# Two lines moved in an attention loop: outputs of a pair of heads after scores and projection instead of before them

## The chip, the cores and the metric

The kernel runs on one core of a Trainium2 chip. The metric is the time of one execution in microseconds (us) on the device. The engines are named as in the profile: PE is TensorE (matmuls; PEld its weight loads), DVE is VectorE, ACT is ScalarE, POOL is GpSimd, and SP is SyncE, which here only issues DMAs. Each engine works off its own list of instructions in the order in which it is written, and waits on semaphores for the other engines.

## The reference, cut to what matters

Six residual blocks run one after the other on x of shape 4 x 512 x 256: a ternary feed-forward, the latent attention of the first layer, the feed-forward again, a mixture of experts, a plain attention, and the experts again. The change lies in the latent attention:

```python
q = (hidden_states @ Wq.T).reshape(b, s, NH, D_Q).transpose(0, 2, 1, 3)
...
scores = jnp.einsum('bhqd,bhkd->bhqk', q_full, k_full) * SCALE
scores = jnp.where(causal, scores, jnp.finfo(scores.dtype).min)
attn = jax.nn.softmax(scores.astype(jnp.float32), axis=-1).astype(v.dtype)
out = jnp.einsum('bhqk,bhkd->bhqd', attn, v)
out = out.transpose(0, 2, 1, 3).reshape(b, s, NH * D_V)
return out @ Wo.T
```

There are 4 batches of 512 rows and 16 heads, so 64 heads in all, and the softmax is causal.

## The kernel before, in words

The function `first` runs this layer as one loop of steps n, one head to a step, with the same step number on every engine. Every fp32 value that a matmul reads is split into a high and a low fp16 part, so each product is three matmuls.

For one head n, in the order of the data: `project` (PE into one of two PSUM banks `a_ps`, line 797; ACT writes the high part of `qT`, line 908; DVE the low part, line 1096) runs two steps ahead. `scores` (PE into `s_ps`, line 812, with the causal mask added by line 814) makes four causal pieces of 512, 384, 128 and 256 columns; `s_ps` is single, so the pieces of head n+1 wait for the exponentials of head n. `maxima` (DVE, line 1103) and `exps` (ACT, line 916, into `p`) follow piece by piece. At the next step `inverse` (DVE, line 1108) takes the reciprocals of the sums when all four exponentials are done; `scale_p` (POOL, lines 1396 and 1398) writes the high part of the normalised p, and `p_low` (DVE, line 1117) the low part, both into `p_hl`. SP then turns a pair of heads, 2m and 2m+1, by four DMA transposes (line 678) from `p_hl` into `pT_arena`; they are issued when `p_low` of the second head of the pair is done, at step 2m+2.

`outputs(m)` belongs to step n = 2m+4 (LAG is 4), so it comes at even steps only. PE waits until the transposes of pair m have landed, and runs 24 matmuls into the one bank `o_ps` (line 826); ACT copies the high part to `oT` (line 923), DVE the low part (line 1122). `add_output(m)` (PE, line 843) multiplies by the output weights at the odd step that follows.

Beside the heads, the steps carry side work at fixed step numbers, in the functions `early`, `late`, `sides` and `side_items`: the layer norms (DVE line 1157, POOL line 1376, ACT line 960), the feed-forward (PE line 750, DVE line 1187), routing, and from step 46 on two indirect DMAs per step issued by POOL (line 1419).

Nothing schedules the work but the order of the code in each engine's block. In a step, the order on DVE is `inverse(n-1)`, `early`, `outputs` (even steps), `maxima(n)`, `p_low(n-1)`, `project(n+2)`, `late`; on ACT `early`, `outputs`, `exps(n)`, `project(n+2)`, `late`; on PE `outputs`, `scores(n)`, `project(n+2)`, `add_output` (odd steps), side items. The loop has 94 steps, and heads run in the first 64.

Of the kernel before, what the change touches and what calls it, by code (L numbers as in the profile page):

```python
# [419 lines left out]
def first(nc, d, G, sem, sb, ps):  # L420
# [5 lines left out]
    N = B * H  # L426
    NP = N // 2
    LAG, TB, RO = 4, 2, 3
# [103 lines left out]
    with ExitStack() as c, nc.Block("first") as block:  # L532
# [66 lines left out]
        def bank(item):  # L599
            return a_ps[bank_no[item] % 2]  # L600
# [21 lines left out]
        def turned_part(n, j, part):  # L622

            flat = pT[n // 2 % TB]
            nth = 2 * (n % 2) + part
            at_, step = (nth * (j + 1) + j) * S + j * P, nth * S + P
            if nth == 0:
                return flat[:, at_:at_ + (TPB - j) * P]
            return flat[:, at_:at_ + (TPB - j) * step].rearrange("p (i s) -> p i s", s=step)[:, :, 0:P]
# [54 lines left out]
        def _(pe):  # L684
            def bank_free(item):
                if bank_no[item] >= 2:
                    pe.wait_ge(*released(banked[bank_no[item] - 2]))
# [99 lines left out]
            def project(n):  # L787
                b, h = divmod(n, H)
                bank_free(("Q", n))
                if b == 0:  # L790
                    pe.wait_ge(aq_out, h // HPB + 1)
                    pe.wait_ge(kv_done, 1)
                if h == 0:
                    pe.wait_ge(turn_out, 2 * turn_no[MID, b] + 2)
                for k in range(KD):
                    for a, x in ((0, 0), (0, 1), (1, 0)):
                        last = pe.matmul(bank(("Q", n))[:, :], q_w[:, k, a, h * P:(h + 1) * P], hT[b % 2][:, k, x, :],
                                         start=k + a + x == 0, stop=k * a == 1)
                last.then_inc(proj_mm, 1)

            def scores(n):
                b, par = n // H, n % 2
                pe.wait_ge(proj_done, n + 1)
                if n % H == 0:
                    pe.wait_ge(kt_out, b + 1)
                for i in order:
                    if n >= 1:
                        pe.wait_ge(exp_done, (n - 1) * PIECES + upto[i])
                    cols_ = (i + 1) * P
                    here = s_ps[:, Q_AT[i]:Q_AT[i] + cols_]  # L810
                    for e, (a, x) in enumerate(((0, 0), (0, 1), (1, 0))):
                        last = pe.matmul(here, qT[par][:, a, i * P:(i + 1) * P], kT[b % 2][:, x, 0:cols_], start=e == 0, stop=e == 2)  # L812
                        if e == 0:
                            pe.matmul(s_ps[:, Q_AT[i] + i * P:Q_AT[i] + cols_], G["ident_b"][:, :], G["mask_b"][:, :],
                                      start=False, stop=False)
                    last.then_inc(s_mm, 1)

            def outputs(m):
                b = m // (H // 2)
                pe.wait_ge(landed[m % TB], 16 * PIECES * (m // TB + 1))  # L820
                if m >= 1:
                    pe.wait_ge(o_done, m)
                for j in range(TPB):
                    for e, (a, x) in enumerate(((0, 0), (0, 1), (1, 0))):
                        for side in range(2):
                            last = pe.matmul(o_ps[side * 64:(side + 1) * 64, j * P:S], c_nat[b % 2][:, j, a, 0:LORA],  # L826
                                             turned_part(2 * m + side, j, x),
                                             start=j + e == 0, stop=j == TPB - 1 and e == 2)
                last.then_inc(o_mm, 1)

            def add_output(m):
                b, pair = divmod(m, H // 2)
                if pair == 0:
                    if b >= 1:
                        pe.wait_ge(y_done, b)
                    for half in range(2):
                        pe.matmul(y_ps[:, half * S:(half + 1) * S], G["blank_b"][:, 0:P], G["blank_b"][:, :], start=True, stop=False)
                if b == 0:
                    pe.wait_ge(av_out, pair // 2 + 1)
                pe.wait_ge(o_done, m + 1)  # L840
                for i in range(TPB):
                    for a, x in ((0, 0), (0, 1), (1, 0)):
                        last = pe.matmul(y_ps[:, i * D:(i + 1) * D], oT[m % RO][:, a, i * P:(i + 1) * P], vo_w[:, pair, x, :],
                                         start=False, stop=pair == H // 2 - 1 and i % 2 == 1 and a == 1)
                last.then_inc(y_mm, 1)
# [30 lines left out]
            def side(item):  # L876
                kind = item[0]
                if kind == "FY":
                    feed(item[1], item[2])
                elif kind == "turn":  # L880
                    turn(item)
                else:
                    {"AQ": absorb_q, "AV": absorb_vo, "FT": turn_tern, "CKV": latent, "KT": turn_keys, "Q": project,
                     "logits": logits, "counts": counts, "live": live}[kind](item[1])
# [5 lines left out]
            for item in opening[3:]:  # L890
                side(item)
            for n in range(END):
                if n % 2 == 0 and 0 <= n - LAG < N:
                    outputs((n - LAG) // 2)
                if n < N:
                    scores(n)
                if n + 2 < N:
                    project(n + 2)
                if n % 2 == 1 and 0 <= n - LAG - 1 < N:
                    add_output((n - LAG - 1) // 2)  # L900
                for item in side_items(n):
                    side(item)

        @block.scalar
        def _(act):
            def project(n):
                act.wait_ge(proj_mm, n + 1)
                act.activation(qT[n % 2][:, 0, :], bank(("Q", n))[:, :], ACT.Copy, scale=scale / W_SCALE).then_inc(proj_hi, 1)
# [10 lines left out]
            def outputs(m):  # L919
                act.wait_ge(o_mm, m + 1)  # L920
                if m >= RO:
                    act.wait_ge(y_mm, m - RO + 1)
                act.activation(oT[m % RO][:, 0, :], o_ps[:, :], ACT.Copy, scale=O_SCALE / P_SCALE).then_inc(o_hi, 1)
# [113 lines left out]
            def late(n):  # L1037
                for b in range(B):
                    a, r = n - base(b), n - H * b
                    if b:  # L1040
                        if a == -21:
                            normalise((IN, b))
                        if a == -12:
                            normalise((MID, b))
                        if a == -11:
                            high((MID, b))
                    if r == 22:
                        normalise((OUT, b))
                    if r == 31:
                        normalise((END_, b))  # L1050
                    if r == 32:
                        high((END_, b))
# [28 lines left out]
            keep_keys(0)  # L1081
            for n in range(END):
                early(n)
                if n % 2 == 0 and 0 <= n - LAG < N:
                    outputs((n - LAG) // 2)
                if n < N:
                    exps(n)
                if n + 2 < N:
                    project(n + 2)
                late(n)  # L1090

        @block.vector
        def _(dve):
            def project(n):
                dve.wait_ge(proj_hi, n + 1)
                dve.scalar_tensor_tensor(qT[n % 2][:, 1, :], bank(("Q", n))[:, :], scale / W_SCALE, qT[n % 2][:, 0, :],
                                         ALU.mult, ALU.subtract).then_inc(proj_done, 1)
# [22 lines left out]
            def outputs(m):  # L1120
                dve.wait_ge(o_hi, m + 1)
                dve.scalar_tensor_tensor(oT[m % RO][:, 1, :], o_ps[:, :], O_SCALE / P_SCALE, oT[m % RO][:, 0, :], ALU.mult,
                                         ALU.subtract).then_inc(o_done, 1)
# [227 lines left out]
            for n in range(END):  # L1351
                if 0 <= n - 1 < N:
                    inverse(n - 1)
                early(n)
                if n % 2 == 0 and 0 <= n - LAG < N:
                    outputs((n - LAG) // 2)
                if n < N:
                    maxima(n)
                p_low(n - 1, range(PIECES))
                if n + 2 < N:  # L1360
                    project(n + 2)
                if n % 2 == 1 and 0 <= n - LAG - 1 < N:
                    add((n - LAG - 1) // 2)
                late(n)
# [928 lines left out]
```

## Time and profile before

| what | value |
|---|---|
| median of 3 runs | 1565.73 us (1564.05 to 1572.04) |
| the profiled execution: its own time | 1559.13 us |
| its span | 1557.4 us |
| mean granted TensorE clock | 0.873 of full speed |
| busy share of the span: PE, DVE, ACT, POOL | 73%, 69%, 46%, 41% |
| scores of the first layer on PE: first to last start | 53.4 to 513.3 us |
| outputs of the first layer on PE: first to last start | 76.7 to 537.0 us |

How to read it: the shares are means over six blocks with different limits, so what a change in one loop is worth is read from that loop's stretch of the trace, about 75 to 540 us here. A row of the timeline gives start, duration, engine, line, operation, output and inputs, a count of merged instructions, and in brackets the idle time of the engine before it and what ended that. A row of the waits gives who waited for whom: total us, times, longest.

### The profile page before, as it was taken

How to read it: one execution, taken by the hardware profiler on the slowest of the kernel's cores; microseconds unless marked ns; L12 is line 12 of the kernel's file. 1: busy time of each engine (PE TensorE's matmuls, PEld its weight loads, DVE VectorE, ACT ScalarE, POOL GpSimd, SP SyncE). 2: the span in 40 equal slices, each digit the busy share in tenths (PEclk: the TensorE clock that was granted, in tenths of full speed). 3: DMA queues.
4: the chain of work that ended last, by engine and by line, in shares of the span. 5: the costliest groups of instructions: out<-in, count | busy, mean ns of one | idle time of the engine just before them, and what ended most of it. 6: DMA issues, size and time to landing. Idle time of an engine off the chain costs nothing. (4 is left out here: it accounts for less than half of the span.)

```text
span 1557.4 us, 28079 instructions
## 1 busy us (share of the span) xinstructions
PE 1138.2 (73%) x10132; PEld 796.2 (51%) x10132; DVE 1076.5 (69%) x2481; ACT 717.3 (46%) x1793; POOL 645.3 (41%) x915
## 2 busy tenths in 40 slices
PE   3887788788777524660699898989999999816540
PEld 2554455555444324660366565667666666616540
DVE  5587787888768445652689876887887778536635
ACT  3555455564544225540565544554545455325520
POOL 2244344454765601773232322335554532104770
PEclk8999889999879857775899999999999999957865
DMA  8186654645646409975386479757764433439968
GB/s 237 46 191 144 140 120 118 143 115 103 146 113 139 92 1 239 226 145 118 79 172 151 80 132 178 177 127 166 168 131 95 88 73 68 69 92 217 219 103 272
DMA packets 474030, 211.65 MB, mean 136 GB/s; under 512 B 352965, under 2 KB 471283, under 8 KB 473888
## 3 DMA queue, kind: packets, MB, share of 16 engines
q1 hardware_dynamic: 456848, 188.49, 54.5%
q0 software_dynamic: 14976, 20.81, 7.0%
q8 instruction: 81, 1.33, 0.4%
q10 hardware_dynamic: 2064, 0.52, 0.2%
q14 instruction: 61, 0.50, 0.1%
HBM read 74.04 MB, written 54.33 MB: 82 GB/s over the span
## 5 line engine op out<-in xcount | busy, mean ns | idle before, releaser
L1848 ACT ACTIVATE p_<-s_ps_,nmax_ 128x512 f32<-128x512 f32 (+3 forms) x256 | 131.4, 525 | 116.6 <-DVE nmax_ L1933 116.6
L916 ACT ACTIVATE p<-s_ps,nmax 128x512 f32<-128x512 f32 (+3 forms) x256 | 131.6, 525 | 109.8 <-DVE nmax L1103 109.5
L2130 POOL TENSOR_SCALAR p_hl_<-p_,rinv_ 128x512 f16<-128x512 f32 (+3 forms) x256 | 160.5, 627 | 22.1
L1398 POOL TENSOR_SCALAR p_hl<-p,rinv 128x512 f16<-128x512 f32 (+3 forms) x256 | 151.7, 593 | 22.1
L2128 POOL TENSOR_SCALAR rinv_s_<-rinv_ 128x4 f32<-128x4 f32 x64 | 14.9, 232 | 333.0 <-DVE rinv_ L1938 301.1
L1947 DVE SCALAR_TENSOR_TENSOR p_hl_<-p_,rinv_s_,p_hl_ 128x512 f16<-128x512 f32 (+3 forms) x256 | 139.2, 564 | 8.3 <-POOL p_hl_ L2130 8.3
L812 PE MATMUL s_ps<-kT,qT 128*128 128x512 f16 (+3 forms) x768 | 140.8, 315 | 4.8 <-ACT p L916 3.5
L826 PE MATMUL o_ps<-pT_arena,c_nat 128*64 128x512 f16 (+3 forms) x768 | 83.9, 389 | 82.7 <-DMA pT_arena<-p_hl 82.7
L1117 DVE SCALAR_TENSOR_TENSOR p_hl<-p,rinv_s,p_hl 128x512 f16<-128x512 f32 (+3 forms) x256 | 143.2, 618 | 0.0
L1716 PE MATMUL s_ps_<-kTh,qT_ 128*128 128x512 f16 (+3 forms) x768 | 129.2, 299 | 7.0 <-DVE kTh L1927 7.0
L1730 PE MATMUL o_ps_<-pT,v 128*128 128x512 f16 (+3 forms) x768 | 116.3, 302 | 17.2 <-issue 11.0
L1103 DVE TENSOR_REDUCE nmax<-s_ps 128x1 f32<-128x512 f32 (+3 forms) x256 | 107.8, 479 | 6.6 <-PE s_ps L812 6.3
L826 PEld LDWEIGHTS o_ps<-pT_arena,c_nat 128*64 128x64 f16 x768 | 50.3, 141 | 117.5 <-DMA pT_arena<-p_hl 89.7
L1730 PEld LDWEIGHTS o_ps_<-pT,v 128*128 128x128 f16 x768 | 72.0, 98 | 72.2 <-issue 16.9
L298 POOL DMA_INDIRECT sums<-ys_,xs_ x48 | 77.6, 1616 | 74.9 <-ACT ys_ L213 57.2
L1933 DVE TENSOR_REDUCE nmax_<-s_ps_ 128x1 f32<-128x512 f32 (+3 forms) x256 | 107.1, 479 | 1.0 <-PE s_ps_ L1716 1.0
L298 POOL DMA_INDIRECT sums<-ys,xs x48 | 76.3, 1589 | 71.6 <-ACT ys L213 56.1
L1703 PE MATMUL a_ps_<-w_v,hT_b 128*128 128x128 f16 x1536 | 96.3, 219 | 7.8 <-DVE kTh L1927 4.5
L1396 POOL TENSOR_SCALAR rinv_s<-rinv 128x4 f32<-128x4 f32 x64 | 14.3, 223 | 206.3 <-DVE rinv L1108 205.6
L1697 PE MATMUL a_ps_<-hT_b,w_q 128*128 128x512 f16 x384 | 94.6, 383 | 1.7 <-ACT hT_b L1879 1.3
L1703 PEld LDWEIGHTS a_ps_<-w_v,hT_b 128*128 128x128 f16 x1536 | 90.0, 98 | 10.9 <-DVE kTh L1927 5.4
L1697 PE MATMUL a_ps_<-hT_b,w_k 128*128 128x512 f16 x384 | 94.7, 383 | 0.0
(279 smaller groups left out, 2618.3 us busy)
## 6 DMA issues: line engine op xcount, KB each, us to landing
sums<-blank_sums SPq DMA_DIRECT2D x32, 512.0 KB, 3.4
rows<-blank_rows SPq DMA_DIRECT2D x8, 1386.0 KB, 8.2
gu<-gupT SPq DMA_DIRECT2D x48, 192.0 KB, 5.5
gu_<-gupT SPq DMA_DIRECT2D x48, 192.0 KB, 5.5
sums_sb<-sums SPq DMA_DIRECT2D x16, 512.0 KB, 5.5
y<-sums SPq DMA_DIRECT2D x16, 512.0 KB, 8.7
xs<-rows SPq DMA_DIRECT2D x12, 462.0 KB, 5.8
xs_<-rows SPq DMA_DIRECT2D x12, 462.0 KB, 5.4
```

What stands on the lines that cost most here:

```text
L298: pool.indirect_dma_start(out=d["sums"][moe][acc], out_offset=bass.IndirectOffsetOnAxis(ap=xs[n % XRING][:, m, D + E:D + E + 1].bitcast(U3 ...
L812: last = pe.matmul(here, qT[par][:, a, i * P:(i + 1) * P], kT[b % 2][:, x, 0:cols_], start=e == 0, stop=e == 2)
L826: last = pe.matmul(o_ps[side * 64:(side + 1) * 64, j * P:S], c_nat[b % 2][:, j, a, 0:LORA], turned_part(2 * m + side, j, x), start=j + e = ...
L916: act.activation(p_tile(n, i), s_ps[:, Q_AT[i]:Q_AT[i] + (i + 1) * P], ACT.Exp, bias=nmax[par][:, i:i + 1], accum_out=total[par][:, i:i + ...
L1117: dve.scalar_tensor_tensor(split_part(n, i, 1), p_tile(n, i), rinv_s[n % 2][:, i:i + 1], split_part(n, i, 0), ALU.mult, ALU.subtract).then ...
L1398: pool.tensor_scalar(split_part(n, i, 0), p_tile(n, i), rinv[par][:, i:i + 1], P_SCALE, ALU.mult, ALU.mult).then_inc(hi_pool, 1)
L1697: last = pe.matmul(to[:, :], w[which][:, k, a, h * P:(h + 1) * P], here[:, k, x, :], start=k + a + x == 0, stop=k * a == 1)
L1703: last = pe.matmul(to[:, j * P:(j + 1) * P], here[:, k, a, j * P:(j + 1) * P], w["V"][:, k, x, h * P:(h + 1) * P], start=k + a + x == 0, s ...
L1730: last = pe.matmul(o_ps[:, j * P:S], v[n % 2][:, j, a, :], turned_part(n, j, x), start=j + e == 0, stop=j == TPB - 1 and e == 2)
L1848: act.activation(p[par][:, Q_AT[i]:Q_AT[i] + cols], s_ps[:, Q_AT[i]:Q_AT[i] + cols], ACT.Exp, bias=nmax[par][:, i:i + 1], accum_out=total[ ...
L1947: dve.scalar_tensor_tensor(split_part(n, i, 1), p[par][:, Q_AT[i]:Q_AT[i] + (i + 1) * P], rinv_s[par][:, i:i + 1], split_part(n, i, 0), AL ...
L2130: pool.tensor_scalar(split_part(n, i, 0), p[par][:, Q_AT[i]:Q_AT[i] + (i + 1) * P], rinv[par][:, i:i + 1], P_SCALE, ALU.mult, ALU.mult).th ...
```

## The change

In each of the three blocks that take part in `outputs`, the call moves from ahead of the step's head work to behind `project`. The lists of POOL and SP stay as they were.

```diff
@@ PE
             for n in range(END):
-                if n % 2 == 0 and 0 <= n - LAG < N:
-                    outputs((n - LAG) // 2)
                 if n < N:
                     scores(n)
                 if n + 2 < N:
                     project(n + 2)
+                if n % 2 == 0 and 0 <= n - LAG < N:
+                    outputs((n - LAG) // 2)
                 if n % 2 == 1 and 0 <= n - LAG - 1 < N:
                     add_output((n - LAG - 1) // 2)
@@ ACT
                 early(n)
-                if n % 2 == 0 and 0 <= n - LAG < N:
-                    outputs((n - LAG) // 2)
                 if n < N:
                     exps(n)
                 if n + 2 < N:
                     project(n + 2)
+                if n % 2 == 0 and 0 <= n - LAG < N:
+                    outputs((n - LAG) // 2)
                 late(n)
@@ DVE
                 early(n)
-                if n % 2 == 0 and 0 <= n - LAG < N:
-                    outputs((n - LAG) // 2)
                 if n < N:
                     maxima(n)
                 p_low(n - 1, range(PIECES))
                 if n + 2 < N:
                     project(n + 2)
+                if n % 2 == 0 and 0 <= n - LAG < N:
+                    outputs((n - LAG) // 2)
```

On DVE, step 18 read from `inverse` of head 17 to its last side work, before (a digit behind a name is the buffer; L1187 is the feed-forward's sum, L1157 a layer norm's statistics):

```order
L1108 RECIPROCAL rinv1<-total1 128x4
L1187 SCALAR_TENSOR_TENSOR x_<-a_ps1,x_ 128x512
L1122 SCALAR_TENSOR_TENSOR oT1<-o_ps,oT1 128x512
L1103 TENSOR_REDUCE nmax0<-s_ps 128x1 x4
L1117 SCALAR_TENSOR_TENSOR p_hl0<-p1,rinv_s1,p_hl0 128x512
L1117 SCALAR_TENSOR_TENSOR p_hl0<-p1,rinv_s1,p_hl0 128x384
L1117 SCALAR_TENSOR_TENSOR p_hl0<-p1,rinv_s1,p_hl0 128x128
L1117 SCALAR_TENSOR_TENSOR p_hl0<-p1,rinv_s1,p_hl0 128x256
L1096 SCALAR_TENSOR_TENSOR qT0<-a_ps0,qT0 128x512
L1157 BN_STATS stats1<-x_ 128x6 x4
```

And the same step on DVE now:

```order
L1108 RECIPROCAL rinv1<-total1 128x4
L1187 SCALAR_TENSOR_TENSOR x_<-a_ps1,x_ 128x512
L1103 TENSOR_REDUCE nmax0<-s_ps 128x1 x4
L1117 SCALAR_TENSOR_TENSOR p_hl0<-p1,rinv_s1,p_hl0 128x512
L1117 SCALAR_TENSOR_TENSOR p_hl0<-p1,rinv_s1,p_hl0 128x384
L1117 SCALAR_TENSOR_TENSOR p_hl0<-p1,rinv_s1,p_hl0 128x128
L1117 SCALAR_TENSOR_TENSOR p_hl0<-p1,rinv_s1,p_hl0 128x256
L1096 SCALAR_TENSOR_TENSOR qT0<-a_ps0,qT0 128x512
L1122 SCALAR_TENSOR_TENSOR oT1<-o_ps,oT1 128x512
L1157 BN_STATS stats1<-x_ 128x6 x4
```

The low part of `oT` (L1122) moved from the third place to behind the low part of `qT` (L1096).

On PE, the end of an odd step and the start of the even step 14 before: `add_output` (L843), a side item (L737), `outputs` (L826), and the first piece of `scores` (L812, L814):

```order
L843 MATMUL y_ps<-vo_w,oT 128x256 x12
L737 MATMUL a_ps<-ident_b,tern 128x128 x8
L826 MATMUL o_ps<-pT_arena,c_nat 64x512 x6
L826 MATMUL o_ps<-pT_arena,c_nat 64x384 x6
L826 MATMUL o_ps<-pT_arena,c_nat 64x256 x6
L826 MATMUL o_ps<-pT_arena,c_nat 64x128 x6
L812 MATMUL s_ps<-kT,qT 128x512
L814 MATMUL s_ps<-mask_b,ident_b 128x128
L812 MATMUL s_ps<-kT,qT 128x512 x2
```

The end of the same even step on PE now: the last piece of `scores`, `project` (L797), `outputs`, the step's side item (L750), and the first matmul of the odd step 15:

```order
L812 MATMUL s_ps<-kT,qT 128x256 x2
L797 MATMUL a_ps<-hT_one,q_w 128x512 x6
L826 MATMUL o_ps<-pT_arena,c_nat 64x512 x6
L826 MATMUL o_ps<-pT_arena,c_nat 64x384 x6
L826 MATMUL o_ps<-pT_arena,c_nat 64x256 x6
L826 MATMUL o_ps<-pT_arena,c_nat 64x128 x6
L750 MATMUL a_ps<-ffn_w,ternT 128x256 x12
L812 MATMUL s_ps<-kT,qT 128x512
```

The 24 matmuls of `outputs` left their place ahead of the even step's scores and stand ahead of the odd step's scores.

## Rows read from the trace of the kernel before

**Rows 1.** Windows: us, busy PE, PEld, DVE, ACT, POOL, clock, DMA, GB/s
```profile
75.00:515.00 440.00, 353.46 (x2838) 222.53 (x2835) 349.41 (x882) 225.33 (x652) 218.30 (x362) 0.90 0.60 134
```

**Rows 2.** Waits from 75 to 515 us: total us, times, longest
```profile
ACT oT L923 <- PE o_ps L826: 89.8, 26, 6.7
DVE oT L1122 <- ACT oT L923: 78.3, 28, 6.2
...
PE o_ps L826 <- DMA pT_arena<-p_hl: 70.0, 25, 4.4
```

**Rows 3.** Timeline of DVE, step 18, from its reciprocal to the next
```profile
177.68 0.16 DVE L1108 RECIPROCAL rinv<-total 128x4 f32<-128x4 f32 x1
178.15 0.69 DVE L1187 SCALAR_TENSOR_TENSOR x_<-a_ps,x_ 128x512 f32<-128x512 f32 x1 [0.30 <-PE a_ps L750]
182.50 0.69 DVE L1122 SCALAR_TENSOR_TENSOR oT<-o_ps,oT 128x512 f16<-128x512 f32 x1 [3.66 <-ACT oT L923]
183.10 1.67 DVE L1103 TENSOR_REDUCE nmax<-s_ps 128x1 f32<-128x512 f32 x4
184.69 1.93 DVE L1117 SCALAR_TENSOR_TENSOR p_hl<-p,rinv_s,p_hl 128x512 f16<-128x512 f32 x4
186.54 0.69 DVE L1096 SCALAR_TENSOR_TENSOR qT<-a_ps,qT 128x512 f16<-128x512 f32 x1
187.15 1.40 DVE L1157 BATCH_NORM_STATS2 stats<-x_ 128x6 f32<-128x256 f32 x4
188.46 0.16 DVE L1108 RECIPROCAL rinv<-total 128x4 f32<-128x4 f32 x1
```

**Rows 4.** Timeline of the other engines around step 18
```profile
171.21 7.23 SPq L678 DMA_TRANSPOSE pT_arena<-p_hl  x4
...
176.63 1.47 PE L750 MATMUL a_ps<-ffn_w,ternT 128*128 128x256 bf16 x12
...
178.23 2.40 POOL L1398 TENSOR_SCALAR p_hl<-p,rinv 128x512 f16<-128x512 f32 x4
...
180.00 1.82 PE L826 MATMUL o_ps<-pT_arena,c_nat 128*64 128x512 f16 x24 [1.90 <-DMA pT_arena<-p_hl]
181.76 0.39 PE L812 MATMUL s_ps<-kT,qT 128*128 128x512 f16 x1
...
183.62 1.46 PE L797 MATMUL a_ps<-hT_one,q_w 128*128 128x512 f16 x6
...
185.90 0.61 ACT L908 ACTIVATE qT<-a_ps 128x512 f16<-128x512 f32 x1
```

**Rows 5.** Timeline of an odd step, 31: POOL and DVE on p
```profile
277.57 2.89 POOL L1398 TENSOR_SCALAR p_hl<-p,rinv 128x512 f16<-128x512 f32 x4
...
278.68 2.32 DVE L1117 SCALAR_TENSOR_TENSOR p_hl<-p,rinv_s,p_hl 128x512 f16<-128x512 f32 x4
```

**Rows 6.** Timeline of ACT and DVE in step 32, behind a layer norm
```profile
282.21 2.07 ACT L960 ACTIVATE rows_sb<-x_,shift,rstd 128x256 f32<-128x256 f32 x4 [1.71 <-POOL shift L1376]
284.19 1.00 ACT L943 ACTIVATE ternT<-a_ps 128x1024 bf16<-128x1024 bf16 x1
...
285.70 0.69 DVE L1122 SCALAR_TENSOR_TENSOR oT<-o_ps,oT 128x512 f16<-128x512 f32 x1 [4.02 <-ACT oT L923]
...
290.64 0.17 DVE L1108 RECIPROCAL rinv<-total 128x4 f32<-128x4 f32 x1
```

**Rows 7.** Waits from 395 to 515 us, where POOL also issues DMAs
```profile
DVE oT L1122 <- ACT oT L923: 26.3, 8, 6.2
POOL rinv_s L1396 <- DVE rinv L1108: 24.9, 12, 7.2
```

**Rows 8.** Waits of SP's DMA queue from 75 to 515 us
```profile
SPq L675 <- DVE p_hl L1117: 230.8, 29, 11.2
```

**Rows 9.** Timeline of step 64, behind the last head
```profile
522.38 2.41 POOL L1398 TENSOR_SCALAR p_hl<-p,rinv 128x512 f16<-128x512 f32 x4
...
524.92 1.93 DVE L1117 SCALAR_TENSOR_TENSOR p_hl<-p,rinv_s,p_hl 128x512 f16<-128x512 f32 x4
```

## The prediction

> **What bounds the kernel now.** I read three views, for the loop's stretch alone: windows (who is busy), waits (who waits for whom), and a timeline of one even step (in which order the waits end). Windows: in the 440 us from 75 to 515, PE is busy 353 us and DVE 349 us, and neither is full [rows 1]. Waits: DVE stands 78.3 us, 28 times, in front of the low part of `oT` (L1122), ACT 89.8 us in front of the high part, and PE 70.0 us in front of `outputs`, for the transposes of `p` [rows 2]. That is one wait seen three times, and DVE's copy of it is most of DVE's idle 90.6 us (440 - 349.4).
>
> The timeline shows why it costs time. In step 18 the transposes are issued from 171.21 and have landed at 180.00, 8.8 us later; PE had been idle for 1.90 us [rows 4]. Then everything is in a row: 1.82 us of matmuls, ACT's copy, DVE's copy at 182.50, and only then the maxima at 183.10 and the low part of p at 184.69 [rows 3, 4], which releases the transposes of the next pair. Summed as a circle of one pair: 8.8 + 1.8 + 1.3 (two copies) + 1.6 (maxima) = 13.5 us, and with the first piece of `p_low` and its signal some 14.3: from the issue at 171.21 to one at about 185.5. So the loop is bound by a chain that runs through the DMA once per pair, with every engine partly idle in it.
>
> **The change part by part.** No work is added or removed. Per pair 24 matmuls, one ACT copy and one DVE copy move behind the step's head work.
>
> *The circle opens.* `maxima` and `p_low` no longer stand behind `outputs(m)`, so the transposes of pair m+1 don't wait for those of pair m. What `outputs` now stands ahead of is the odd step's `scores`, one step later. Its matmuls are also what SP's transposes of pair m+2 wait for; but SP's waits are put down to DVE's p [rows 8], two steps later, so that costs nothing. `add_output` comes after the odd step's scores and projection, so it has over 3 us in hand. POOL's list doesn't change.
>
> *One ordinary even step, worked through.* Step 18 takes 10.8 us now, 177.68 to 188.46 [rows 3]. In the new order PE goes from the feed-forward, which ends at 178.1, straight to the scores; scores and projection took 181.76 to 185.08, 3.3 us, so PE comes to `outputs` at 181.4, after the landing at 180.0: no wait; done at 183.2 [rows 4]. DVE: side work until 178.8, maxima 178.9 to 180.6, then `p_low`. ACT's projection copy ended 3.4 us after the maxima began (186.51 against 183.10) [rows 3, 4], so here at 182.3. `p_low` ends at 182.9 (see the next part), DVE's projection copy at 183.5, ACT's copy of `oT` at 183.9, DVE's at 184.6, statistics (1.40) at 185.9. The next reciprocal comes at 185.9 instead of 188.46: 2.5 us saved of a wait of 3.66, a share of 0.68.
>
> *What it gives back: `p_low` beside POOL.* In step 18, POOL's four pieces (2.40 us) were done before DVE's `p_low` began, since DVE was waiting; `p_low` took 1.93 [rows 3, 4]. In an odd step without that wait they overlap, and take 2.89 and 2.32 [rows 5]. Even steps become like odd ones: 0.4 us each on DVE, 0.5 on POOL. It is inside the share above.
>
> *Steps behind a layer norm.* ACT's normalisation waits for POOL, and ACT is late with it: in step 32 until 285.19, when the landing no longer matters [rows 6]. Exponentials and projection copy then take another 2.6 us, by my estimate (the 3.4 less 0.8 for the first maximum, half of the four's 1.67), to 287.8; DVE's copies end at 289.2, against 290.64 now: 1.4 us of a wait of 4.02, a share of 0.36. Three of the 22 even steps before 395 us are like this; I take 9 us of wait for them, somewhat under three times 4.02.
>
> *The late stretch.* From 395 us POOL also issues two indirect DMAs per step. There DVE waits 26.3 us, and POOL has 24.9 us of waiting left [rows 7]; less 0.5 us for each of 9 even steps, 20.4. POOL can't save more than that, and DVE's share would be 0.68 x 26.3 = 17.9. Two engines that near to full don't meet without gaps; I take 14.
>
> *The end.* At step 64 `p_low` of the last head no longer stands behind `outputs`: POOL's first piece of it is done near 523.1 (a third of 2.41 after 522.38), and it began at 524.92 [rows 9]: 1.5 us.
>
> *Sum.* Before 395 us: 78.3 - 26.3 = 52.0, of which 9 at 0.36 and 43 at 0.68: 32.5; I take 30, since some of these waits come from other PE work. 30 + 14 + 1.5 = 45.5 us. The profiled execution took 1559.1, so 1513.6; the median of the runs is 1.0042 times the profiled time, so 1520.
>
> **Bounds.** At best all of the 78.3 us and the 1.5 go: 1479.3, or 1485 on the median's scale. At worst, of the cases I want covered, 15 us stay saved: 1544, or 1550.
>
> **The rivals.** About 0.5%, 7.8 us, is what a measurement of this kernel tells from no change.
>
> *All of it comes back.* DVE fills every gap and neither `p_low` beside POOL nor ACT's lateness costs what I put down. For it: three engines have slack in the plain steps. Against it: 0.4 us per even step is in the rows, and DVE, 349 us busy of some 370, would be 94% full, with PE beside it. 65 to 80 us saved: 1485 to 1500.
>
> *DVE and POOL exclude each other.* If `p_low` and `scale_p` ran strictly one after the other, they would take 1.93 + 2.41 = 4.3 us from POOL's start, where the odd step takes 3.4 (277.57 to 281.00) [rows 5, 9]. That is 0.9 us more in each of 30 even steps, 27 us: 18.5 saved, 1547. Against it: the odd steps have this overlap already and show the lower price. The Trainium skill, page "SBUF — State Buffer", section "Who interferes with whom", says that a DVE instruction with two SBUF inputs contends with a GpSimd instruction that reads SBUF, and the page treats the port as locked for a whole instruction. By that the sum would be this rival's; the rows of the odd step agree with a part of it only, 0.4 us and not 1.3.
>
> *A late landing, now ahead of the odd step's scores: slower.* Place: PE, between `project(n+2)` and `scores(n+1)`. In the worked step, outputs end at 183.2 and the odd step's first maximum could start 0.8 later, at 184.0, where DVE wants it at 186.0. So the landing may come 2.0 us after PE (181.4) without cost, that is 12.2 us from issue instead of 8.8. Beyond that each us is lost; after another 2.5 the gain is gone: from about 14.7 us between issue and landing the loop is slower. At 16.2 it would cost some 1.5 us in each of 30 pairs: 45 us, 1610. For it: the same transfers are packed into a shorter time, with the DMA at 0.60 busy now [rows 1]. Against it: that rises to about 0.67, and a landing that takes twice as long would be needed.
>
> *It doesn't matter.* If side work on ACT and POOL, not the landing, ends most steps, the wait only changes its name: step 32's kind everywhere, less the cost of `p_low`; 0 to 8 us saved. Against it: ACT itself waits 89.8 us for `outputs` [rows 2], so it isn't late in most steps.
>
> **How the numbers follow.** My forecast, 25 to 65 us saved (1500 to 1541): 0.62. All of it back: 0.14. DVE and POOL exclude each other, or a landing late by a little (1541 to 1558): 0.15. No difference: 0.06. Slower: 0.03. The range from 1485 to 1550 holds the forecast, nearly all of the second case and half of the third, 0.83. Faster by over 0.5%: 0.62 + 0.14 + 0.15 = 0.91; the same 0.06; slower 0.03.
>
> **What would show it.** The circle is right if PE's wait for the transposes (70.0 us) falls under 15 and DVE's wait in front of L1122 (78.3) under 20. The worked step is right if the last `outputs` starts near 492 instead of 537. The give-back is right if the mean of L1117 rises for even steps from 1.93 to about 2.3 for the four. The late stretch is right if POOL's wait for the reciprocals there falls to under 12 us. I am wrong if the wait for the transposes stays over 40 us in front of `outputs`, or if DVE's idle time reappears in front of L1103 (odd steps' scores late) or L1096 (ACT late) with over 30 us together.

## The result, and the profile after

| | before | after |
|---|---|---|
| median of 4 runs each | 1567.86 us (1564.05 to 1572.04) | 1523.64 us (1518.11 to 1524.31) |
| ratio, with its 95% interval | | 0.971 [0.9674, 0.9746] |
| the profiled execution and its span | 1559.13, 1557.4 | 1518.11, 1516.4 |
| scores of the first layer: last start on PE | 513.4 | 472.8 |
| `outputs` of the first layer: last start on PE | 537.0 | 496.2 |

The kernel became 2.9% faster. The span is 41.0 us shorter, and the last `outputs` start 40.8 us earlier: all of the gain is in the first layer's loop.

**The loop as a whole.** Windows of the kernel after, columns as in [rows 1]; the second row is the stretch in which POOL issues indirect DMAs too:

```profile
75.00:474.20 399.20, 339.28 (x2847) 209.87 (x2845) 354.06 (x884) 223.28 (x652) 237.98 (x361) 0.96 0.69 148
...
365.00:470.00 105.00, 81.16 (x670) 49.27 (x671) 85.11 (x220) 50.48 (x154) 81.16 (x109) 0.93 0.63 134
```

The first window ends 40.8 us earlier than that of [rows 1], as the last `outputs` start 40.8 us earlier, so both hold the same part of the loop. DVE's work rose a little (354.06 us, 349.41 before), but it lies in 399.2 us and not in 440. Its idle time went from 90.6 to 45.1 us: 45.5 us of waiting are gone, 4.7 us of work have come on top, and 40.8 us are the gain of this stretch.

**The waits** of the kernel after from 75 to 470 us, columns as in [rows 2]:

```profile
ACT p L916 <- DVE nmax L1103: 135.7, 55, 6.8
POOL rinv_s L1396 <- DVE rinv L1108: 125.6, 45, 8.3
...
DVE p_hl L1117 <- POOL p_hl L1398: 21.3, 42, 3.8
...
PE s_ps L812 <- ACT p L916: 16.9, 15, 2.5
...
ACT oT L923 <- PE o_ps L826: 8.8, 7, 4.5
DVE oT L1122 <- ACT oT L923: 7.4, 7, 4.4
PE o_ps L826 <- DMA pT_arena<-p_hl: 6.1, 4, 4.5
```

The wait that was seen three times is nearly gone: 89.8, 78.3 and 70.0 us [rows 2] became 8.8, 7.4 and 6.1. (Over the whole execution, the part behind 470 us with it, PE's went from 82.7 us to 12.3.) ACT and POOL now wait for DVE, so DVE sets the pace in most steps. A new row stands among DVE's own waits: 21.3 us for POOL's pieces of `p`.

**Step 18** of the kernel after, on DVE from reciprocal to reciprocal, then SP and PE (timeline, as in [rows 3, 4]):

```profile
165.74 0.16 DVE L1108 RECIPROCAL rinv<-total 128x4 f32<-128x4 f32 x1
166.38 0.69 DVE L1187 SCALAR_TENSOR_TENSOR x_<-a_ps,x_ 128x512 f32<-128x512 f32 x1 [0.48 <-PE a_ps L750]
167.08 1.85 DVE L1103 TENSOR_REDUCE nmax<-s_ps 128x1 f32<-128x512 f32 x4
168.85 1.93 DVE L1117 SCALAR_TENSOR_TENSOR p_hl<-p,rinv_s,p_hl 128x512 f16<-128x512 f32 x4
170.70 0.69 DVE L1096 SCALAR_TENSOR_TENSOR qT<-a_ps,qT 128x512 f16<-128x512 f32 x1
171.91 0.69 DVE L1122 SCALAR_TENSOR_TENSOR oT<-o_ps,oT 128x512 f16<-128x512 f32 x1 [0.53 <-ACT oT L923]
172.52 1.39 DVE L1157 BATCH_NORM_STATS2 stats<-x_ 128x6 f32<-128x256 f32 x4
173.83 0.16 DVE L1108 RECIPROCAL rinv<-total 128x4 f32<-128x4 f32 x1
...
158.33 6.97 SPq L678 DMA_TRANSPOSE pT_arena<-p_hl  x4
...
169.42 1.82 PE L826 MATMUL o_ps<-pT_arena,c_nat 128*64 128x512 f16 x24
```

The step takes 8.1 us instead of 10.8 (173.83 - 165.74). `outputs` comes to PE 11.1 us after the issue of its transposes (169.42 - 158.33) and has no bracket: nothing was waited for.

**The late stretch** of the kernel after, where POOL's work fills the step (timeline of POOL, then of DVE):

```profile
397.03 0.98 POOL L1419 DMA_INDIRECT rows<-rows_sb,slot  x1 [0.30 <-issue]
398.08 0.22 POOL L1396 TENSOR_SCALAR rinv_s<-rinv 128x4 f32<-128x4 f32 x1
398.38 3.51 POOL L1398 TENSOR_SCALAR p_hl<-p,rinv 128x512 f16<-128x512 f32 x4
...
399.11 0.78 DVE L1117 SCALAR_TENSOR_TENSOR p_hl<-p,rinv_s,p_hl 128x512 f16<-128x512 f32 x1
400.30 0.62 DVE L1117 SCALAR_TENSOR_TENSOR p_hl<-p,rinv_s,p_hl 128x384 f16<-128x384 f32 x1 [0.41 <-POOL p_hl L1398]
401.19 0.35 DVE L1117 SCALAR_TENSOR_TENSOR p_hl<-p,rinv_s,p_hl 128x128 f16<-128x128 f32 x1 [0.28 <-POOL p_hl L1398]
...
401.93 0.48 DVE L1117 SCALAR_TENSOR_TENSOR p_hl<-p,rinv_s,p_hl 128x256 f16<-128x256 f32 x1 [0.39 <-POOL p_hl L1398]
```

POOL goes from scatter to scale without a wait for DVE; its four pieces take 3.51 us, and DVE stops in front of the last three of its own. The two engines now take turns. A piece of 384 columns on POOL, first in step 18, where no `p_low` runs beside it, then in this step:

```profile
167.06 0.58 POOL L1398 TENSOR_SCALAR p_hl<-p,rinv 128x384 f16<-128x384 f32 x1
...
399.17 1.09 POOL L1398 TENSOR_SCALAR p_hl<-p,rinv 128x384 f16<-128x384 f32 x1
```

The second starts 0.06 us behind DVE's piece of 512 columns (399.11), and takes 0.51 us more. That is the rule in this trace, worked out from the records of all 256 pieces. 112 of them take over 0.03 us more than the shortest of their size, and 110 of these began while DVE was inside a piece of `p_low`, the other two less than 0.06 us before DVE began one. Of the other 144, none did, the last 0.13 us of a DVE piece apart. What the delayed pieces lost makes 38.2 us; in the kernel before it was 15.4, in 51 pieces. That difference of 22.8 us is the growth of POOL's work.

The groups of instructions on the page of the kernel after (busy us, mean ns of one, idle before them):

```profile
L1398 POOL TENSOR_SCALAR p_hl<-p,rinv 128x512 f16<-128x512 f32 (+3 forms) x256 | 174.4, 681 | 22.1
...
L1117 DVE SCALAR_TENSOR_TENSOR p_hl<-p,rinv_s,p_hl 128x512 f16<-128x512 f32 (+3 forms) x256 | 147.5, 622 | 30.3 <-POOL p_hl L1398 30.3
```

The same two groups before:

```profile
L1398 POOL TENSOR_SCALAR p_hl<-p,rinv 128x512 f16<-128x512 f32 (+3 forms) x256 | 151.7, 593 | 22.1
...
L1117 DVE SCALAR_TENSOR_TENSOR p_hl<-p,rinv_s,p_hl 128x512 f16<-128x512 f32 (+3 forms) x256 | 143.2, 618 | 0.0
```

So DVE's pieces became longer by 4.3 us in all, POOL's by 22.7, and DVE now waits 30.3 us for POOL's.

### The profile page after: what moved, and what is told of

Its sections match the earlier page's. It is cut to its first block and busy times, and to the rows that moved or that the text cites. A ratio compares the mean times of both kernels' runs of the same rounds, so it can differ in the third digit from the quotient of the medians.

```text
span 1516.4 us, 28079 instructions
## 1 busy us (share of the span) xinstructions
PE 1126.1 (74%) x10132; PEld 784.4 (52%) x10132; DVE 1080.7 (71%) x2481; ACT 715.5 (47%) x1793; POOL 660.8 (44%) x915
## 5 line engine op out<-in xcount | busy, mean ns | idle before, releaser
L916 ACT ACTIVATE p<-s_ps,nmax 128x512 f32<-128x512 f32 (+3 forms) x256 | 131.6, 525 | 142.5 <-DVE nmax L1103 142.4
L1398 POOL TENSOR_SCALAR p_hl<-p,rinv 128x512 f16<-128x512 f32 (+3 forms) x256 | 174.4, 681 | 22.1
L1117 DVE SCALAR_TENSOR_TENSOR p_hl<-p,rinv_s,p_hl 128x512 f16<-128x512 f32 (+3 forms) x256 | 147.5, 622 | 30.3 <-POOL p_hl L1398 30.3
L812 PE MATMUL s_ps<-kT,qT 128*128 128x512 f16 (+3 forms) x768 | 141.1, 313 | 18.5 <-ACT p L916 16.9
L1730 PE MATMUL o_ps_<-pT,v 128*128 128x512 f16 (+3 forms) x768 | 116.3, 302 | 16.7 <-issue 11.1
L1103 DVE TENSOR_REDUCE nmax<-s_ps 128x1 f32<-128x512 f32 (+3 forms) x256 | 107.3, 477 | 8.3 <-PE s_ps L812 7.8
L298 POOL DMA_INDIRECT sums<-ys,xs x48 | 72.7, 1515 | 75.0 <-ACT ys L213 57.5
L812 PEld LDWEIGHTS s_ps<-kT,qT 128*128 128x128 f16 x768 | 64.6, 102 | 59.9 <-issue 28.5
L1744 PE MATMUL y_ps_<-w_o,oT_ 128*128 128x256 f16 x768 | 94.3, 273 | 0.1
L1927 DVE SCALAR_TENSOR_TENSOR v<-a_ps_,v 128x512 f16<-128x512 f32 x64 | 44.1, 689 | 66.4 <-ACT v L1839 66.2
```

The source lines that it names most:

```text
L298: pool.indirect_dma_start(out=d["sums"][moe][acc], out_offset=bass.IndirectOffsetOnAxis(ap=xs[n % XRING][:, m, D + E:D + E + 1].bitcast(U3 ...
L916: act.activation(p_tile(n, i), s_ps[:, Q_AT[i]:Q_AT[i] + (i + 1) * P], ACT.Exp, bias=nmax[par][:, i:i + 1], accum_out=total[par][:, i:i + ...
L1117: dve.scalar_tensor_tensor(split_part(n, i, 1), p_tile(n, i), rinv_s[n % 2][:, i:i + 1], split_part(n, i, 0), ALU.mult, ALU.subtract).then ...
L1398: pool.tensor_scalar(split_part(n, i, 0), p_tile(n, i), rinv[par][:, i:i + 1], P_SCALE, ALU.mult, ALU.mult).then_inc(hi_pool, 1)
L1730: last = pe.matmul(o_ps[:, j * P:S], v[n % 2][:, j, a, :], turned_part(n, j, x), start=j + e == 0, stop=j == TPB - 1 and e == 2)
```

## The experiments

The theory: a circle of one pair, transposes, `outputs`, DVE's copy, maxima, `p_low`, transposes, set the pace before; taking `outputs` out of DVE's head work opens it. The first rival: the gain comes from one engine's list alone. The second: landings are late with the new order too, and only the slack has moved.

**One engine's list alone.** In e1 only PE has the new order, in e2 only ACT and DVE (against before):

```diff
# e1, PE only
-                if n % 2 == 0 and 0 <= n - LAG < N:
-                    outputs((n - LAG) // 2)
                 if n < N:
                     scores(n)
                 if n + 2 < N:
                     project(n + 2)
+                if n % 2 == 0 and 0 <= n - LAG < N:
+                    outputs((n - LAG) // 2)
```

> Only TensorE's list is changed: outputs stand behind scores and projection there; ScalarE and VectorE keep outputs ahead of their head work. My theory (the circle closes on VectorE, where the copy of oT stands ahead of maxima and p_low): the circle stays, and outputs end 0 to 1.4 us later per pair, so 1560 to 1600 us. Rival (it is TensorE's order that frees the loop): about 1525 us.

> Only ScalarE's and VectorE's lists are changed; TensorE keeps outputs ahead of scores. My theory: scores still wait for the landing, so the circle now runs 8.8 (issue to landing) + 1.8 (outputs) + 0.8 (first scores) + 1.6 (maxima) + 0.8, only the two copies of 1.3 us are replaced by 0.8: some 0.5 us per pair saved, 1540 to 1560 us. Rival (it is VectorE's order that frees the loop): about 1525 us.

e1: 1583.11 us, ratio 1.0091 [1.006, 1.0123]. e2: 1558.61 us, 0.9944 [0.9922, 0.9966]. The first rival falls: the parts give +0.9% and -0.6%, the whole -2.9%. Their waits from 75 to 500 us, e1's first row, e2's the other two:

```profile
DVE oT L1122 <- ACT oT L923: 96.0, 28, 8.7
...
DVE nmax L1103 <- PE s_ps L812: 70.3, 29, 7.1
PE o_ps L826 <- DMA pT_arena<-p_hl: 69.2, 24, 5.6
```

In e1 the transposes have landed (4.4 us of waits), but DVE's maxima still stand behind the copy of a result that PE now makes later: 96.0 us. In e2 the copy has moved out of the way, but PE still holds the scores back until the landing, and the wait of 78.3 us has become one of 70.3 us in front of the maxima. So neither list alone opens the loop. In e1 the chain is no longer the one through the DMA: it runs through scores, projection, `outputs`, the copies and the maxima of the same step.

**The landing made later, in both kernels.** Four DMAs of one element stand on SP ahead of each pair's transposes:

```diff
+                sp.wait_ge(lo_dve, PIECES * n + 1)
+                for e in range(4):
+                    at_ = m * 4 + e
+                    sp.dma_start(pause[0:1, at_:at_ + 1], minus_half[0:1, 0:1]).then_inc(paused, 16)
```

> The kernel before, with four extra one-element DMAs issued by SP ahead of each pair's transposes, some 0.59 us each, so each landing is about 2.4 us later. My theory (the loop before is a circle through the landing): 2.4 us are lost in each of 27 to 32 pairs, 1625 to 1645 us. Rival (engines are the bound, the wait is slack): under 20 us lost.

> The changed kernel with the same four extra DMAs ahead of each pair's transposes. My theory: the landing has 3.4 us in hand in an ordinary step, more than 2.4, so 0 to 12 us are lost, 1523 to 1536 us. Rival (the wait was only moved to the odd step's scores): 2.4 us in each of 30 pairs, about 1595 us.

On SP they cost the same in both; a row of e3, then one of e4:

```profile
154.14 2.38 SPq L678 DMA_DIRECT2D pause<-minus_half  x4
...
157.23 2.36 SPq L678 DMA_DIRECT2D pause<-minus_half  x4
```

e3: 1645.47 us, 1.0511 [1.0459, 1.0562]: 79 us more than the 1566.26 of the kernel before beside it, or 2.5 us in each of 32 pairs, where the delay is 2.4. The match is not exact: the matmuls of `outputs` also took 101.2 us in e3 instead of 83.9. e4: 1520.11 us, 0.9694 [0.9651, 0.9736]: no loss, as the interval overlaps that of after. PE's wait for the transposes from 75 to 500 us rose from 12.3 us to 34.8 in e4, and the time did not follow:

```profile
PE o_ps L832 <- DMA pT_arena<-p_hl: 34.8, 18, 5.7
```

This is the plainest reading of the case: before, a later landing went into the loop's time nearly us for us; after, 2.4 us cost nothing.

**How much later it may come.** e5 has ten such DMAs in the kernel after instead of four.

> The changed kernel with ten extra DMAs ahead of each pair's transposes, 5.9 us. My theory: 3.4 us of it are in hand, 2.5 us are lost in each of 30 pairs, some 75 us: 1580 to 1610 us, near or above the kernel before. Rival (the slack is much larger, the loop no longer depends on the landing): under 1545 us.

1559.83 us, 0.9957 [0.9928, 0.9985], between the theory and the rival. SP's rows of e5 show one reason why it prices neither:

```profile
159.94 6.21 SPq L678 DMA_DIRECT2D pause<-minus_half  x10
166.19 5.94 SPq L683 DMA_TRANSPOSE pT_arena<-p_hl  x4
172.17 0.60 SPq L74 DMA_DIRECT2D sums<-blank_sums  x1
172.88 6.22 SPq L678 DMA_DIRECT2D pause<-minus_half  x10
```

Here SP issues without a gap: 6.21 + 5.94 + 0.60 makes 12.8 of the 12.94 us from pair to pair. In this part the loop ran at the pace of SP's issues, a new bound of the experiment's own making. It isn't the bound all along: from 75 to 540 us SP waited 17 times, 40.9 us, for DVE's `p_low` ahead of a pair, nearly all of it behind 200 us. What held those pairs, e5 doesn't separate. So e9 delays the transposes without work on SP, by a wait until the exponentials of the next odd head, 2m+3 for the pair 2m and 2m+1, are done:

```diff
+                sp.wait_ge(exp_done, PIECES * min(n + 3, N))
```

> The changed kernel, with SP waiting, ahead of each pair's transposes, until the exponentials of the next odd head are done, one step later; the queue itself stays free, unlike in the run with ten extra DMAs, where SP was busy 12.9 us per pair. The landing comes some 5 us later. My theory (3.4 us in hand): 1.6 to 2 us lost in each of 30 pairs, 1565 to 1585 us. Rival (the slack is 5 us or more, and the run with ten DMAs lost its time on SP's queue alone): 1515 to 1535 us.

1619.17 us, 1.0349 [1.0318, 1.038]: slower than before, and by more than expected. e9 on SP, on PE, on ACT, then SP again:

```profile
159.94 5.94 SPq L679 DMA_TRANSPOSE pT_arena<-p_hl  x4
...
167.43 3.41 PE L827 MATMUL o_ps<-pT_arena,c_nat 128*64 128x512 f16 x24 [4.32 <-DMA pT_arena<-p_hl]
171.60 0.63 PE L813 MATMUL s_ps<-kT,qT 128*128 128x512 f16 x1
...
176.39 0.48 ACT L917 ACTIVATE p<-s_ps,nmax 128x256 f32<-128x256 f32 x1
...
177.02 5.88 SPq L679 DMA_TRANSPOSE pT_arena<-p_hl  x4
```

This is a circle again: issue, landing and `outputs` 7.5 us later, the odd step's scores behind `outputs`, their exponentials, the next issue, 17.1 us after the last. A part of its length is that the 24 matmuls take 3.41 us here and not 1.82. The rival "late landing ahead of the odd step's scores: slower" thus exists as a mechanism. But the delay grew with the loop, so e9 does not say from how late a landing the change loses.

**POOL in the late stretch.** e6 leaves out the indirect DMAs of the first batch except the first two, so the batch's rows are not scattered and what follows the loop works on blank rows; only the loop is compared.

```diff
                 if t == 0 and k == 0:
                     move()
                     pool.reg_add(due, due, 32)
                     return
+                if b == 0:
+                    return
```

> The changed kernel, with the 30 indirect DMAs of the first batch's rows after the first two left out of GpSimd's list in steps 46 to 61; those rows are not written, so everything behind the first layer's routing works on blank rows, and only the time up to the last outputs is compared. My theory (GpSimd is the bound of the last 18 head steps): the wait of VectorE for GpSimd in front of L1117 falls from 30 to under 15 us, and the last outputs start 10 to 16 us earlier than 496.2 us. Rival (VectorE alone is the bound there): under 4 us earlier.

1503.28 us in its one run. The last `outputs` start at 480.9 instead of 496.2, 15.3 us earlier. In the stretch from 345 to 456 us DVE's wait for POOL falls from 17.4 to 2.9 us. POOL there, a row of e6:

```profile
401.41 2.89 POOL L1398 TENSOR_SCALAR p_hl<-p,rinv 128x512 f16<-128x512 f32 x4
```

2.89 us for the pieces that took 3.51 in the kernel after: POOL isn't late, so its second piece has begun before DVE's first, and fewer of its pieces start behind one of DVE's. POOL's load is what held the late stretch back.

**Two SBUF operands on DVE beside POOL.** e7 makes `p_low` from `p` alone and leaves the subtraction of the high part out.

```diff
-                    dve.scalar_tensor_tensor(split_part(n, i, 1), p_tile(n, i), rinv_s[n % 2][:, i:i + 1], split_part(n, i, 0),
-                                             ALU.mult, ALU.subtract).then_inc(lo_dve, 1)
+                    dve.tensor_scalar(split_part(n, i, 1), p_tile(n, i), rinv_s[n % 2][:, i:i + 1], None, ALU.mult).then_inc(lo_dve, 1)
```

> The changed kernel, with the low part of p computed from p alone, so the subtraction of the high part is left out and VectorE reads one SBUF operand instead of two there. My theory (the two engines slow each other on p): GpSimd's pieces of scale_p fall from a mean of 681 ns to about 600, VectorE's wait for them from 30 us to about 20, and the loop ends 12 to 25 us earlier. Rival (GpSimd is slow for another reason, its own DMAs): scale_p stays at 660 ns or more, and the time within 8 us.

1499.37 us, 0.9581 [0.9537, 0.9625]. The groups on the page of e7:

```profile
L1397 POOL TENSOR_SCALAR p_hl<-p,rinv 128x512 f16<-128x512 f32 (+3 forms) x256 | 147.7, 577 | 22.1
...
L1117 DVE TENSOR_SCALAR p_hl<-p,rinv_s 128x512 f16<-128x512 f32 (+3 forms) x256 | 108.5, 467 | 28.3 <-POOL p_hl L1397 28.3
```

POOL's pieces are back at 577 ns, but the run doesn't show that the second operand is what made them 681. A DVE piece with one operand delays POOL too; in e7 a POOL piece of 384 columns alone, then DVE's piece of 512 and the POOL piece that starts behind it:

```profile
393.18 0.59 POOL L1397 TENSOR_SCALAR p_hl<-p,rinv 128x384 f16<-128x384 f32 x1
...
398.63 0.48 DVE L1117 TENSOR_SCALAR p_hl<-p,rinv_s 128x512 f16<-128x512 f32 x1
398.65 0.90 POOL L1397 TENSOR_SCALAR p_hl<-p,rinv 128x384 f16<-128x384 f32 x1
```

The delay is 0.31 us here and 0.51 in the kernel after: DVE's piece is shorter (0.48 against 0.78 us), and so is what POOL waits for. Counted as above, 78 of 256 pieces are delayed in e7, 77 of them by a DVE piece that was running, and they lose 10.8 us and not 38.2. The expected fall of DVE's wait for POOL to 20 us did not come: 28.3, since `p_low` itself is also shorter (467 ns) and DVE comes to POOL's next piece sooner. How much of the 24 us is either, this run can't say. A version that keeps the subtraction and takes the operand from elsewhere wasn't tried.

**Work taken from POOL.** e8 gives the last of the four pieces of `scale_p` to ACT, e10 the last two; ACT makes them ahead of the step's exponentials.

```diff
# e10
+            def scale_piece(n):
+                act.wait_ge(scaled, n + 1)
+                for i in order[2:4]:
+                    act.activation(split_part(n, i, 0), p_tile(n, i), ACT.Copy, scale=rinv_s[n % 2][:, i:i + 1]).then_inc(hi_act, 1)
...
-                for i in order:
+                for i in order[0:2]:
```

> The changed kernel, with the last of the four pieces of scale_p (256 columns) moved from GpSimd to ScalarE, ahead of the step's exponentials; the values are the same. My theory (GpSimd is the bound of the late head steps and shares p with VectorE): GpSimd gets 0.5 to 0.7 us per step shorter, 8 to 15 us saved, 1508 to 1516 us. Rival (ScalarE then starts the exponentials 0.4 us late and VectorE waits in front of the low part of qT): 0 to 15 us lost.

> As the run in which ScalarE takes the last piece of scale_p, with the last two pieces (128 and 256 columns) on ScalarE. My theory (GpSimd is still the bound of the late steps, ScalarE has room): 3 to 8 us less than the 1503.5 us of one piece. Rival (ScalarE's exponentials start 0.8 us late, and VectorE waits for them in front of the low part of qT): 0 to 15 us more.

e8: 1503.55 us, 0.9616 [0.9569, 0.9662]. e10: 1497.49 us, 0.9594 [0.9556, 0.9633]: both beat before and after, e10 by 4.1% and, by the two ratios, some 1.2%; e8 did better than either theory had it. The intervals of e8 and e10 overlap, so what the second piece adds isn't clear of noise. Groups on the page of e10:

```profile
L1128 DVE SCALAR_TENSOR_TENSOR p_hl<-p,rinv_s,p_hl 128x512 f16<-128x512 f32 (+3 forms) x256 | 132.5, 575 | 9.3 <-POOL p_hl L1409 9.1
...
L914 ACT ACTIVATE p_hl<-p,rinv_s 128x128 f16<-128x128 f32 (+1 forms) x128 | 51.1, 447 | 84.6 <-POOL rinv_s L1407 84.5
```

DVE's wait for POOL fell from 30.3 to 9.1 us, and its pieces from 622 to 575 ns. ACT took 51.1 us of work more, and had the room: in the kernel after it waited 142.4 us for the maxima, in e10 84.5 us for POOL's scaled reciprocals and 10.4 for the maxima.

**Where on PE.** e11 puts `outputs` between `scores` and `project` on PE, with ACT and DVE as in the change.

```diff
                 if n < N:
                     scores(n)
-                if n + 2 < N:
-                    project(n + 2)
                 if n % 2 == 0 and 0 <= n - LAG < N:
                     outputs((n - LAG) // 2)
+                if n + 2 < N:
+                    project(n + 2)
```

> The changed kernel with TensorE's outputs between scores and projection instead of behind both; ScalarE's and VectorE's lists as in the changed kernel. My theory: TensorE comes to outputs 1.3 to 1.5 us earlier, near the landing, and the projection, which ScalarE and VectorE want next, is late where the landing is: 1525 to 1545 us. Rival (the place behind the projection plays no part, the landing is always there): 1515 to 1525 us.

1526.51 us, 0.9761 [0.9725, 0.9798]: its interval overlaps that of after, so the place on PE by itself is worth little, as long as it is behind the scores. It doesn't decide between the two expectations, which meet at 1525.

## Why the prediction was right, and where its steps were off

The forecast was 1520 us, the result 1523.64, for the reason given. Step by step:

- **The circle opens: right, and shown.** Before, a later landing goes into the time nearly in full (e3); after, 2.4 us of it cost nothing (e4); half of the change leaves the wait where it was or moves it (e1, e2). Both numbers named as its test hold: PE's wait for the transposes is 6.1 us (under 15), DVE's in front of L1122 is 7.4 (under 20); up to 500 us they are 12.3 and 16.5.
- **The worked step: right in the sum, 8.1 us where 8.2 was worked out, but two of its terms were not.** `p_low` was to run beside POOL and take 2.3 us; it took 1.93, as nothing overlapped: POOL's pieces ended at 168.68 (166.28 and 2.40 us), and `p_low` began at 168.85. The prediction's own figures had no overlap here either: its maxima end at 180.6, POOL's pieces at 178.23 + 2.40 = 180.63. The rest was later: the maxima began 1.34 us after the reciprocal instead of 1.2, and DVE waited 0.53 us for ACT's copy of `oT` instead of the 0.4 that lie between 183.5 and 183.9. These cancel, by luck. In step 20 the overlap is there and the prices are those of the prediction, 2.89 and 2.34 us:

```profile
180.57 2.89 POOL L1398 TENSOR_SCALAR p_hl<-p,rinv 128x512 f16<-128x512 f32 x4
...
181.67 2.34 DVE L1117 SCALAR_TENSOR_TENSOR p_hl<-p,rinv_s,p_hl 128x512 f16<-128x512 f32 x4
```

- **Before the late stretch: 30 us, measured 29.7.** The rows had given 32.5, and the step to 30 had no figure behind it. The first indirect DMA of the stretch starts at 357.59 instead of 387.33.
- **The late stretch: 14 us, measured 10.9.** The last scores start 40.6 us earlier, of which 29.7 are from before. POOL's wait for the reciprocals from 365 us on is 6.7 us, under the 12 named, so POOL is the bound there as was said, and e6 shows it. The step that failed is the size of POOL's own work: it was taken as at most 2.89 us for four pieces, with `p_low` done 3.4 us after POOL's start; in 11 of the last 18 steps they take 3.45 us or more, and `p_low` is done after 4.0 (398.38 to 402.41 in the step shown). There DVE waits for POOL, so the end of each POOL piece releases a DVE piece, which starts 0.06 us before POOL's next one; POOL then waits for DVE, and DVE for POOL. In e7 a piece in this stretch takes 0.61 us (39.00 us for 64), against 0.71 in the kernel after (41.83 for 59).
- **The end: 1.5 us, measured 0.2** (40.8 less 40.6). In the tail, DVE waits 9.0 us for ACT's copy of `oT` and 8.9 us for POOL's pieces; `p_low` was not what ended last. The 1.5 itself was short of its rows: from 523.2 to 524.92 are 1.7.
- **What it gives back: right before the late stretch, another form in it.** Even steps were to pay 0.4 us on DVE and 0.5 on POOL. In the even steps up to 44 that is what the records show: the median of the four pieces went from 1.93 to 2.32 us on DVE and from 2.40 to 2.89 on POOL. In the late stretch POOL's pieces become longer and DVE's hardly, so the means over all steps are 593 to 681 ns and 618 to 622, and DVE pays by waiting: 30.3 us in all, of which 15.8 are from 365 to 470 and 8.9 behind that.
- **The rival "DVE and POOL exclude each other"** was put at 1547, and that time did not come; but its mechanism is there, and the argument against it was wrong. The prediction read the odd step as a lower price than exclusion. By the records of single pieces it is exclusion: a piece of POOL that starts inside one of DVE's ends late by what is left of that piece, less some 0.13 us. What was too high is the price of 4.3 us. It added up whole durations, but POOL's first piece runs beside the maxima, and the start and the last 0.13 us of a DVE piece need no turn. In step 20 both are through 3.44 us after POOL's start, in the late stretch 4.03. The Trainium skill, page "SBUF — State Buffer", section "Who interferes with whom", says that such a pair contends for an exclusive lock, and the trace agrees: 0.58 us for a POOL piece alone, 1.09 behind a DVE piece that started 0.06 us earlier.
- **The rival "slower by a late landing"**: e4 bears out 2.4 us of the 3.4 us of slack (by the loop's time; PE did wait). Its full size, and the 14.7 us at which the gain was to be gone, stay open: e5 ran into SP's issues, e9 into a circle of its own. DVE's waits for the odd step's scores did not come (6.2 us in front of L1103, 2.9 in front of L1096; over 30 was the mark).

Sum: 29.7 + 10.9 + 0.2 = 40.8 us, where 45.5 were forecast. Of the 4.7 us missing, 3.1 are the late stretch and 1.3 the tail.

## What to carry to other kernels

When one wait shows on three engines in a row, look for the circle it closes, and move the waiting work behind the head work on all of them: here one list alone moved the wait, or made things worse. A cheap delay put into the suspected link, in the kernel before and in the one after, said more here than the reading of waits. And when a wait goes, ask which two engines now work at the same time that did not before, and whether they slow each other: here that is where part of the gain was given back. Look at single pieces for it, not at means: which of the two starts first decided who waited.

## What was not expected of the hardware

- POOL's 256 pieces of `scale_p`, the same instructions on the same shapes, take 593 ns in the kernel before, 681 after, and 577 beside DVE's shorter pieces of e7. In each of the three traces a piece is late when it starts while a piece of `p_low` is running (51, 110 and 77 times) and on time when it doesn't; the three exceptions among 768 began less than 0.06 us ahead of DVE's piece.
- The granted TensorE clock rose with the gaps closed: 0.90 in the loop before [rows 1], 0.96 after, 0.85 from 75 to 575 us in e9. The 24 matmuls of `outputs` take 1.82 us in step 18 of the kernel after, and 3.41 us in e9 behind a wait of 4.32. The prediction counted nothing for it, and no run separates what it gave.
- A DMA of one element takes SP some 0.6 us to issue (2.38 us for four, 6.21 for ten): a delay made of ten of them already filled SP.
